# A transformer block with a routed expert layer: new places for the second pair's routing, the rows of the expert slots, the last expert tiles, gathers and norms

## The edit

Rows of slots become an operation of their own on the sync engine, issued for tile s+3 in step s and ahead of the weights; they wait only for the transpose of tile j-4. The second pair's norms, transposes, logits, choice, counting and scatter move from before the first pair's items to among them. The transposes of the gates leave `att_T` for an operation of their own, before the items. Expert steps are laid out anew: two beside the first pair's states, one beside each first-pair item, one beside every second projection tile, two beside the second pair's states, one beside every second second-pair item; the last ones fall into the first steps of the layers. A gather is issued in two halves of four transfers, and the second norm is cut into statistics, power and application at different steps. In the layers GpSimd's inverse norms come ahead of the early operations, and the first pair's second linear attention starts one step later and is spread over about twice as many steps. Parts of the diff that only declare semaphores, pass arguments on, or note which semaphore frees a PSUM bank are left out.

```diff
@@ -101,7 +101,7 @@
            ("weigh_values", 3), ("transpose_qk", 1), ("project_out", 4)),
     "ACT": (("raw", 0), ("probs_moved", 3), ("early", 0), ("squares", 0), ("out_moved", 4), ("values", 0), ("exps", 2), ("qk_moved", 1)),
     "DVE": (("rotate", 1), ("rotate1", 0), ("early", 0), ("less_max", 2), ("sums", 0), ("normalise", 3), ("updated", 4)),
-    "POOL": (("early", 0), ("inverse_norms", 1), ("scale", 1), ("rotate2", 0)),
+    "POOL": (("inverse_norms", 1), ("early", 0), ("scale", 1), ("rotate2", 0)),
     "SP": (("values_before", 0), ("early", 0)),
 }
 LAST = 4
@@ -130,10 +130,12 @@
         for _ in range(k):
             s = at[0]
             if s <= SLOT_TILES + 1:
-                for name, j in (("moe_load", s + MOE_SLOTS - 2), ("moe_T", s), ("moe_H", s - 1), ("moe_Y", s - 2)):
-                    if s == 0 and name == "moe_load":
-                        for i in range(j):
-                            put(name, i)
+                if s == 0:
+                    for j in range(MOE_SLOTS - 2):
+                        put("moe_load", j)
+                    for j in range(MOE_SLOTS - 1):
+                        put("moe_rows", j)
+                for name, j in (("moe_rows", s + MOE_SLOTS - 1), ("moe_load", s + MOE_SLOTS - 2), ("moe_T", s), ("moe_H", s - 1), ("moe_Y", s - 2)):
                     if 0 <= j < SLOT_TILES:
                         put(name, j)
                 at[0] += 1
@@ -157,17 +159,37 @@
 
     def beside_first(i):
 
-        if i < ITEMS and i % 4 == 0:
-            put("scatter", 1, i // 4)
-        experts(i >= 2)
+        for b in second:
+            if i == b:
+                put("norm_xn", b)
+                put("norm_xhat", b)
+            if i == b + 1:
+                put("xn_T", b)
+                put("xhat_T", b)
+            if i == b + 3:
+                put("logits", b)
+        if i == 8:
+            put("choose", 1)
+        if i == 9:
+            put("route", 1)
+        if 10 <= i < 14:
+            put("scatter", 1, i - 10)
+        experts(i < ITEMS)
 
     def beside_second(i):
-        if i in (0, 4):
-            put("gather", i // 4)
-        if i in (9, 13):
-            put("combine", (i - 9) // 4)
-            put("norm1", (i - 9) // 4)
-        experts(1)
+        if i in (0, 2, 4, 6):
+            put("gather", i // 4, i // 2 % 2)
+        for b in first:
+            if i == 4 * b + 6:
+                put("combine", b)
+                put("norm1_stats", b)
+            if i == 4 * b + 7:
+                put("norm1_power", b)
+            if i == 4 * b + 8:
+                put("norm1", b)
+            if i == 4 * b + 10:
+                put("state_T", b, 0)
+        experts(i % 2 and i < ITEMS)
 
     first, second = range(U), range(U, B)
     for b in first:
@@ -193,25 +215,14 @@
         put("scatter", 0, c)
     for k in range(4, U * T):
         qkvg(k)
-    for b in second:
-        put("norm_xn", b)
-        put("norm_xhat", b)
-    for b in second:
-        put("xn_T", b)
-        put("xhat_T", b)
-    for name in ("gates", "gating"):
+    for name in ("gates", "gating", "elu"):
         for b in first:
             put(name, b)
-    for b in second:
-        put("logits", b)
-    put("choose", 1)
-    for b in first:
-        put("elu", b)
-    put("route", 1, on=("PE",))
     for b in first:
         put("q_T", b)
         put("states", b)
-    put("route", 1, on=("DVE",))
+        put("gates_T", b)
+        experts(1)
     items(0, beside_first)
     for name in ("att_T", "project0"):
         for b in first:
@@ -220,7 +231,7 @@
     put("tables", 0)
     for k in range(U * T, B * T):
         qkvg(k)
-        experts(1)
+        experts(k % 2)
     for name in ("gates", "gating", "elu"):
         for b in second:
             put(name, b)
@@ -228,14 +239,13 @@
     for b in second:
         put("q_T", b)
         put("states", b)
+        put("gates_T", b)
+        experts(1)
     items(1, beside_second)
-    for b in first:
-        put("state_T", b, 0)
     for name in ("att_T", "project0"):
         for b in second:
             put(name, b)
             experts(1)
-    experts(SLOT_TILES)
     put("layers", 0)
 
     beside = {}
@@ -243,18 +253,22 @@
     def at_step(s, where, *stage):
         beside.setdefault((s, where), []).append(stage)
 
-    def linear(p, s):
+    def linear(p, s, pace):
         at_step(s, "late", "l1_start", p)
         for j, name in enumerate(LINEAR):
             for u in range(U):
-                at_step(s + (j + u) // 2, "late", name, p * U + u)
-
-    linear(0, 0)
+                at_step(s + (j + u) // pace, "late", name, p * U + u)
+
+    linear(0, 1, 1)
     for b in second:
-        at_step(b - U, "late", "gather", b)
-        at_step(b + 2, "late", "combine", b)
-        at_step(b + 2, "late", "norm1", b)
-        at_step(b + 4, "late", "state_T", b, 0)
+        u = b - U
+        for c in range(2):
+            at_step(2 * u + c + 1, "late", "gather", b, c)
+        at_step(2 * u + 3, "late", "combine", b)
+        at_step(2 * u + 3, "late", "norm1_stats", b)
+        at_step(2 * u + 4, "late", "norm1_power", b)
+        at_step(2 * u + 5, "early", "norm1", b)
+        at_step(2 * u + 5, "late", "state_T", b, 0)
     for l in range(L):
         for p in range(PAIRS):
             s = tile_number(p * U + U - 1, l, T - 1) + LAST
@@ -268,8 +282,9 @@
                     at_step(s + 4, "late", "state_T", p * U + u, l + 1)
                 else:
                     at_step(s + 4, "late", "final", p * U + u)
-    linear(1, L * TILES + 1)
+    linear(1, L * TILES + 1, 2)
     for s in range(L * TILES + LAST + 4):
+        experts(1)
         for engine, operations in STEPS.items():
             for name, behind in operations + (("late", 0),):
                 if name in ("early", "late"):
...
@@ -697,8 +712,12 @@
                         sp.wait_ge(y0_done, j - MOE_SLOTS + 1)
                     e = sp.value_load(tile_expert[0:1, j:j + 1], min_val=0, max_val=E - 1)
                     sp.dma_start(pack[:, j % MOE_SLOTS], A["pack"][bass.ds(e, 1)].rearrange("e p c -> p (e c)")).then_inc(pack_loaded[j % MOE_SLOTS], 16)
+
+                def moe_rows(j):
+                    if j >= MOE_SLOTS:
+                        sp.wait_ge(xsT_done, j - MOE_SLOTS + 1)
                     if j % PAIR_TILES == 0:
-                        sp.wait_ge(scattered[p], 16 * 2 * TOKENS)
+                        sp.wait_ge(scattered[j // PAIR_TILES], 16 * 2 * TOKENS)
                     sp.dma_start(xs[:, j % MOE_SLOTS], rows_of_tile(slot_rows, j)).then_inc(xs_loaded[j % MOE_SLOTS], 16)
 
                 def moe_store(j):
...
@@ -761,17 +782,16 @@
                             g.indirect_dma_start(slot_rows[p][:], bass.IndirectOffsetOnAxis(ap=slot[:, i, n:n + 1], axis=0),
                                                  tiles(xhat, n // T, n % T), None).then_inc(scattered[p], 16)
 
-                def gather(b):
-
-                    if b % U == 0:
+                def gather(b, c):
+
+                    if b % U == 0 and c == 0:
                         for i in range(MOE_SLOTS):
                             pool.wait_ge(y_stored[i], 16 * (((b // U + 1) * PAIR_TILES - 1 - i) // MOE_SLOTS + 1))
-                    if b >= 2:
+                    if b >= 2 and c == 0:
                         pool.wait_ge(combined, b - 1)
-                    for c in range(2):
-                        for t in range(T):
-                            g.indirect_dma_start(got[:, b % 2, (c * T + t) * P:(c * T + t + 1) * P], None, out_rows[b // U][:],
-                                                 bass.IndirectOffsetOnAxis(ap=slot[:, c, b * T + t:b * T + t + 1], axis=0)).then_inc(gathered[b], 16)
+                    for t in range(T):
+                        g.indirect_dma_start(got[:, b % 2, (c * T + t) * P:(c * T + t + 1) * P], None, out_rows[b // U][:],
+                                             bass.IndirectOffsetOnAxis(ap=slot[:, c, b * T + t:b * T + t + 1], axis=0)).then_inc(gathered[b], 16)
 
                 def rotate2(b, l, t):
                     k, s = tile_number(b, l, t), b % 2
...
@@ -816,8 +836,9 @@
                         if t + 1 < T:
                             for u in range(U):
                                 k_times_v(p, t + 1, u)
+                    if name == "norm1_power":
+                        rsqrt_var(i, 1)
                     if name == "norm1":
-                        rsqrt_var(i, 1)
                         pool.wait_ge(xn_ready[i], 2)
                         g.memset(hT[:, i, 0:1], 0.0).then_inc(zeros_ready, 1)
                         g.tensor_tensor(x[:, i], x[:, i], bc(bvo[:, 1, :], 1, T), ALU.add).then_inc(l1_bo, 1)
...
@@ -1358,9 +1380,10 @@
                         attended(*i)
                     if name == "project0":
                         projected(i)
-                    if name == "norm1":
+                    if name == "norm1_stats":
```

(35 more changed lines are left out.)

## The computation

```python
xn = _layernorm(x)
x = x + _L0_attn_ref(xn, ...) + _L0_ffn_ref(xn, ...)
xn = _layernorm(x)
x = x + _L1_attn_ref(xn, ...) + _L1_ffn_ref(xn, ...)

# _L0_ffn_ref: K = 2 of E = 8 experts, FF = 512
logits = x @ router_W + router_b
w, idx = jax.lax.top_k(logits, K)
gates = einsum(one_hot(idx), softmax(w))
xhat = (x - mu) * jax.lax.rsqrt(var + EPS)
h = xhat[:, :, None, :] * ln_g + ln_b
a = gelu(einsum('bseh,ehf->bsef', h, W1) + b1)
y = einsum('bsef,efh->bseh', a, W2) + b2 + x[:, :, None, :]
out = einsum('bseh,bse->bsh', y, gates)

# _L1_ffn_ref: DEPTH = 2 layers, 8 heads of 64, windows of 64 tokens
# each: shift, q/k/v, l2norm, rotary, softmax over own and previous window, wo, shift, layernorm, gated MLP
```

## Where the time went without the edit

| what | value |
|---|---|
| time, median of 3 runs | 763.42 us (763.08 to 764.17) |
| profiled execution: its time, its span | 766.54 us, 764.7 us |
| PE, DVE, ACT, POOL busy share of the span | 80%, 62%, 47%, 55% |
| chain that ended last, by engine | PE 51%, DVE 16%, POOL 12%, DMA 9% |
| longest lines of that chain | PE ps L1446 10%, DMA arena<-slot_rows 8% |
| q1, the sync queue's transfers | 39030 packets, 48.67 MB |
| issue to landing: pack, rows of a slot tile | 3.9 us, 3.7 us (medians) |

### Profiler output for the unedited kernel

The page is one execution under the profiler, slowest core; times in us unless marked ns, Lnnn a source line. Parts: engine busy times, 40 slices in busy tenths (PEclk is TensorE's granted clock), DMA queues, the critical chain, the costliest instruction groups (busy, mean ns, idle before and its releaser), DMA issues.

```text
span 764.7 us, 13763 instructions
## 1 busy us (share of the span) xinstructions
PE 614.6 (80%) x5096; PEld 458.9 (60%) x5096; DVE 470.5 (62%) x980; ACT 362.3 (47%) x650; POOL 419.0 (55%) x291
## 2 busy tenths in 40 slices
PE   4606987985889684776599979999799998898867
PEld 3405776775778442554477665767557675566654
DVE  7697652327358431468658965689856788656153
ACT  2101545356644332345377636567554775535322
POOL 3467720010781148865688884478963888732220
PEclk9957999999999677898789989999989999899999
DMA  9930575476574001101001110011100110102001
GB/s 277 293 122 14 161 200 169 140 186 194 159 221 138 4 7 35 27 16 29 15 15 23 29 23 15 15 23 23 29 15 13 25 23 15 29 2 56 1 1 28
DMA packets 41143, 53.74 MB, mean 70 GB/s; under 512 B 5059, under 2 KB 29430, under 8 KB 41078
## 3 DMA queue, kind: packets, MB, share of 16 engines
q1 hardware_dynamic: 39030, 48.67, 23.3%
q0 software_dynamic: 2048, 4.20, 1.8%
HBM read 36.22 MB, written 9.18 MB: 59 GB/s over the span
## 4 chain that ended last, share of the span: by engine, by line
PE 51%; DVE 16%; POOL 12%; DMA 9%; ACT 4%; issue 4%; SPq 3%; DVEq 0%; POOLq 0%; ACTq 0%
PE ps L1446 10%; DMA arena<-slot_rows 8%; PE ps L1615 6%; POOL rn L792 4%; PE ps L1703 4%; PE ps L1591 3%; PE ps L1583 3%; PE ps L1858 3%; PE ps L1846 3%; PE ps L1847 3%; PE ps L1655 3%; POOL arena L799 2%; POOL arena L773 2%; POOL rstd L728 2%; PE ps L1683 2%
## 5 line engine op out<-in xcount | busy, mean ns | idle before, releaser
L1446 PE MATMUL ps<-cst,arena 128*128 128x128 f32 x782 | 128.8, 298 | 88.0 <-POOL arena L799 44.2
L1446 PEld LDWEIGHTS ps<-cst,arena 128*128 128x128 f32 x782 | 95.1, 150 | 129.8 <-POOL arena L799 47.0
L792 POOL TENSOR_TENSOR rn<-ssq,cst 128x16 f32<-128x16 f32 x32 | 94.5, 2953 | 34.8 <-DVE ssq L1295 34.3
L786 POOL TENSOR_TENSOR arena<-arena,tabs 128x512 f32<-128x512 f32 x64 | 95.2, 1508 | 9.8 <-ACT arena L897 9.8
L799 POOL TENSOR_TENSOR arena<-arena,rn 128x1024 f32<-128x1024 f32 x32 | 66.6, 2081 | 43.3 <-DVE arena L1286 39.4
L1277 DVE TENSOR_TENSOR arena<-arena,tabs 128x1024 f32<-128x1024 f32 x32 | 47.0, 1470 | 43.1 <-ACT arena L897 43.1
L1615 PE MATMUL ps<-wqkv,arena 128*128 128x512 f32 x128 | 65.6, 638 | 2.8 <-ACT arena L885 2.0
L897 ACT ACTIVATE arena<-ps 128x1024 f32<-128x1024 f32 x32 | 32.9, 1027 | 73.0 <-PE ps L1615 73.0
L961 ACT ACTIVATE arena<-ps,arena 128x128 f32<-128x128 f32 x184 | 52.6, 369 | 19.9 <-PE ps L1583 19.8
L955 ACT ACTIVATE arena<-ps,arena 128x128 f32<-128x128 f32 x46 | 21.0, 456 | 66.3 <-PE ps L1446 66.3
L751 POOL TENSOR_TENSOR arena<-arena 128x1152 f32<-128x1152 f32 x16 | 35.6, 2249 | 30.6 <-DVE arena L1147 27.9
(11 more groups left out here) (189 smaller groups left out, 1330.2 us busy)
## 6 DMA issues: line engine op xcount, KB each, us to landing
arena<-in_pack SPq DMA_DIRECT2D x46, 515.0 KB, 3.9
arena<-arena SPq DMA_DIRECT2D x56, 130.0 KB, 2.3
slot_rows<-arena SPq DMA_DIRECT2D x2, 1472.0 KB, 12.3
arena<-slot_rows SPq DMA_DIRECT2D x46, 64.0 KB, 3.7
out_rows<-arena SPq DMA_DIRECT2D x46, 64.0 KB, 3.4
wqkv<-in_L_ffn_wqkv SPq DMA_DIRECT2D x1, 1536.0 KB
x<-in_x SPq DMA_DIRECT2D x4, 256.0 KB, 5.2
out<-x SPq DMA_DIRECT2D x4, 256.0 KB, 2.6
```

The source lines that it names most:

```text
L786: last = g.tensor_tensor(o[:, :, :, a:a + HD], q[:, :, :, c:c + HD], bc(tabs[:, l, 1, t, :, a:a + HD], 2, H1), ALU.mult)
L792: g.tensor_tensor(rn[:, b % 2], ssq[:, b % 2], mhalf, ALU.pow).then_inc(rn_ready, 1)
L1446: return nc.tensor.transpose(dst, src, ident)
```

## Measured

Change in run time: -3.5%.

The changed kernel takes 739.37 us (median of 4 runs, 737.98 to 740.53), the kernel before 763.79 us on the same chip; the ratio is 0.9653, 95% interval 0.9616 to 0.9690. The profiled execution has a span of 738.7 us.

What follows compares the result with a forecast made beforehand. The prediction took the kernel, where the change acts, to be bound by turns of waiting rather than by one engine; 12 + 8 + 8 + 9 - 4 = 33 us of gain, so 730 us, range 710 to 750.

Steps and rivals of the forecast that it cites:

- The rows: In the expert steps: rows asked for one step earlier, ahead of the weights, leave the chain of waits; gain 12 us.
- The second pair's choice away from the start: Between 40 and 80 us: second pair's norms, top two and routing, 11 us of VectorE work, leave; gain 8 us.
- The slow clock between 240 and 280 us: 240 to 280 us, PE clock 0.70: first pair's combine and norm spread over items, experts beside projections; gain 8 us.
- Two expert steps in the layers' first tiles: In the first layer tiles: two expert steps moved there cost 4 us.
- The layers' first tiles: First layer tiles: new order around GpSimd's bias addition and inverse norms, halved gathers, slower linear attention save about 9 us.

## Looking back

### Why the direction and the size were nearly right, and two of the five terms were not

The main cause: the rows of an expert tile were asked for too late and behind the weights, and TensorE (PE) waited for them, 23.7 us in 28 waits in the kernel before. With the rows asked for a step earlier and ahead of the weights, and nothing else changed, these waits are gone and the kernel before goes from 765.3 us on that chip to 750.3 us (ratio 0.9804, interval 0.9721 to 0.9888). The second cause is the part of the change in the layers' first tiles (inverse norms first, gathers in halves and later, norms in three parts, a slower linear attention): added to the rows, it brings the ratio to 0.9646 (0.9594 to 0.9699), the same as the whole change with 0.9653 (0.9616 to 0.9690). The new layout of the expert steps and the moved choice of the second pair add nothing that can be measured. The forecast was 730 us from a sum of 33 us; the time is 739.4 us, and the time saved is 24.4 us. That they lie so near has some luck in it: 16 of the 33 us, the moved choice and the clock, did not come, and the layers' first tiles brought more than their term.

- **The rows, forecast 12 us: the step holds.** The argument was that a step waits about 3.7 us for the rows of a tile, that without this the weights close a turn of about 2.5 us a step, and that PE has idle time to gain. The changed trace shows the weights on the chain (3.77 and 3.12 us from issue to landing) and 2.50 us a step. With the rows alone the kernel gains 15.0 us, and 12 us lies inside the interval; its layers start 22.7 us earlier (250.8 instead of 273.5 us). One detail was wrong: the argument had the weights needed a step later, by the first product of their tile, but ScalarE's copy of the tile's rows already waits for them, because it scales by numbers that are loaded with them.
- **The second pair's choice away from the start, forecast 8 us: wrong.** The argument counted 11 us of VectorE work out of a stretch where VectorE was the busiest engine, into items where VectorE had room. The first pair's items do begin earlier, their first product at 60.4 instead of 64.5 us, but the first pair's projection ends at 141.8 us, before at 140.7 us (the new layout has put three more expert steps ahead of this point). With the choice alone put back where it was, and the rest as changed, the same point comes at 139.0 us and the kernel takes 737.0 us. What the step left out is the order on PE: it takes the moved transposes in order among the items, waited 4.2 us for one norm alone, and that norm stood still beside GpSimd's products.
- **The slow clock between 240 and 280 us, forecast 8 us: moved, not gained.** The argument was that spreading the first pair's combine and norm over the items keeps PE fed. The granted clock there rose from 0.70 to 0.91, but in the 40 us before it fell from 1.00 to 0.83, as PE now waits among the second pair's items: 8.8 us in two waits for VectorE (below), which takes the first pair's combine and statistics in one piece between them, 204.95 to 208.5 us on the chain. Moreover, half of the expert steps left these items, where they filled PE's waits: with the rows alone, 15 steps beside the items and their last expert product done at 231.3 us, the items end at 238.4 us; with the whole change and 8 steps beside them, they end at 239.2 us and six of the 48 steps are still to come.
- **Two expert steps in the layers' first tiles, forecast 4 us of cost: right in kind.** The layers' first tile starts 5.3 us after the last projection (254.2 to 259.5 us), in the kernel before 0.9 us after it (272.7 to 273.5 us). Between them stand the last step laid beside the projections and the first of the two in the layers; no run isolates their cost.
- **The layers' first tiles, forecast 9 us: more gain, in part by another mechanism.** The argument was the bias addition and inverse norms that follow each other on GpSimd, gathers in halves and a slower linear attention. The first eight tiles take 110.1 us instead of 122.8 us, 12.7 us less. Moving the second pair's gathers one step later, with the rows, already shortens these tiles from 125.1 to 118.3 us: sixteen gather issues at about 1.25 us stood ahead of the first two tiles' inverse norms. With all of the layers' part and the rows the tiles take 110.8 us. How the other 7.5 us divide among halves, order, cut norms and pace stays open; the two bias additions of 3.23 us that the argument named are on the chain of the kernel before and not on that of the changed one.
- **The sum.** The terms were added as if each idle microsecond could be gained once for each of them. With the rows fetched as before in the whole change, the ninth tile of the layers starts only 3.4 us later, though PE waits 14.3 us for the rows again, while the rows alone had brought this tile forward by 20.4 us: the rows and the new layout gain largely the same time.

PE's waits in the changed kernel between 200 and 245 us (engine, line, awaited: us in total, times, longest):

```profile
PE ps L1573 <- DVE arena L1213: 8.8, 2, 4.9
```

VectorE itself was held up among the second pair's items, from the changed kernel's timeline (start us, us, engine, line, operation), first VectorE and then GpSimd:

```profile
211.39 0.45 DVE L1213 TENSOR_TENSOR arena<-arena,ps 128x288 f32<-128x288 f32 x1
211.88 4.83 DVE L1217 TENSOR_SCALAR den<-arena 128x32 f32<-128x32 f32 x1
216.74 0.35 DVE L1219 RECIPROCAL den<-den 128x32 f32<-128x32 f32 x1
```

```profile
211.31 1.06 POOL L749 TENSOR_TENSOR rstd<-ve,cst 128x4 f32<-128x4 f32 x1
212.35 4.32 POOL L772 TENSOR_TENSOR arena<-arena 128x1152 f32<-128x1152 f32 x2
```

An addition to 32 values a partition, 0.18 us elsewhere, lasts until GpSimd's second product ends at 216.67 us.

### What to carry to other kernels

Where a small load is on the chain, ask when it could have been issued by its own buffer, not by that of the big load it travels with; here that alone gave 15.0 us, where the whole change gives 24.4 us. Filler work (expert steps) belongs beside stages that wait for another engine; moving it out of them, and other work into an engine's order among them, gave back here what it gained elsewhere. In a pipeline that is filling, issues on an engine that each tile needs can stand on the chain, as sixteen gathers did here: put transfers that are needed late behind the first tiles' work. And don't add gains that draw on the same idle time: take each part alone and each part away.

### What the runs showed of the hardware

Small VectorE operations from SBUF to SBUF (adding or subtracting a scalar) stood still while GpSimd multiplied two tensors in SBUF: 4.83 instead of 0.18 us for 128x32 values, and 5.03 instead of 1.11 us for four of 128x128. The one of 128x32 stood through two GpSimd products in a row. Of the four, the first two took their usual 0.34 us before GpSimd began, the third lasted 2.32 us, to the end of the first product, and the fourth 2.28 us, to the end of the second. VectorE's products from PSUM and its sums over the items' partial results ran at their usual 0.76 and 0.74 us beside another two such products of GpSimd (198 to 199.5 us of the changed kernel). The Trainium skill, page "SBUF — State Buffer", section "SBUF: two separate sides", says that VectorE in some modes and GpSimd take a shared pair of ports as an exclusive lock for a whole instruction, the other one blocked; the traces agree with that (4.83 us beside 4.32 us of products), and no run here isolates it. What the traces add is that a waiting operation was passed over by a second product in one case and let in between the two in the other.

An indirect gather of 128 rows held GpSimd for 0.94 to 1.86 us of issue (median 0.945 us in the kernel before) with mostly 0.30 us of idle time ahead of it, so the sixteen of the second pair cost it some 21 us (16.6 + 4.6 us).
